# Second cross attention: rows normalised twice are written by the stage before, the query path goes first, and the last eight row tiles are finished as one group

## The chip, the cores and the metric

The kernel runs on one core of one Trainium2 chip. The core has five engines with queues of their own: TensorE (PE, with PEld for its weight loads), VectorE (DVE), ScalarE (ACT), GpSimd (POOL) and SyncE (SP, which here only issues DMAs). They meet through semaphores. The metric is the time of one execution on the device in microseconds (us), lower is better.

## The reference, cut to what matters

A decoder of two layers over 2048 rows of 256 features (two sequences of 1024). Each layer is an attention, a cross attention to 77 context rows per sequence, and a mixture of experts, and a layer norm over the 256 features follows each of the six. The change is in the second layer's cross attention and in what hands its input over:

```python
x = _layernorm(x + _L1_attn_ref(x, ...))          # stage before: slot_layers
x = _layernorm(x + _L1_xattn_ref(x, ctx_1024, ctx_1024, ...))

def _L1_xattn_ref(q, k, v, norm_w, norm_b, norm1_w, norm1_b, Wq, bq, Wk, bk, Wv, bv, Wo, bo):
    qn = layernorm(q, norm_w, norm_b)
    kn = layernorm(k, norm_w, norm_b)
    vn = layernorm(v, norm_w, norm_b)
    Q, K, V = (heads of qn @ Wq + bq, kn @ Wk + bk, vn @ Wv + bv)     # 16 heads of 16
    O = softmax(scale * Q K^T) V + Q
    out = transpose(0, 2, 1, 3) of O, then reshape to (b, l, 256)
    return layernorm(out, norm1_w, norm1_b) @ Wo + bo + out
```

So a row is normalised twice in a row: once as the output of the stage before, once as the query input. The transposition ahead of the reshape makes one output row out of pieces of 16 rows; the kernel calls its copies for that the regrouping.

## The kernel before, in words

The program is a chain of stages with a barrier over all engines between them: `window_attention`, `cross_attention` (layer 0), `moe` (layer 0), `slot_projections`, `causal_attention`, `slot_layers`, `cross_attention` (layer 1) and `moe` (layer 1). A tile is 128 rows; there are T = 16 tiles, TB = 8 to a sequence, and groups of G = 4 tiles. There is no scheduler: the order on each engine is the order in which the code issues, and semaphores hold an engine until another has counted far enough.

`slot_layers` ends with a loop over the 16 tiles (`pipeline(dve, T, G, ...)` and its like). In one step PE scores a tile (L2019), transposes the rows of the next (`turn_rows`, L2010), transposes probabilities (L2026) and multiplies with the values (L2033). DVE in a step: `add` and its `statistics` (L2089, L2059 to L2063), `norm_y` (L2098, which writes the finished tile into X), then `norm_z` (L2068, which writes `e_rows`, the input of PE's next L2010). POOL takes `power_y` (L2001) and then `add_z` (L1997). Its tensor `oflat` is `v_all`, which is free once a tile has been used.

`cross_attention` for layer 1 has four parts.

1. The lead-in. DVE takes the moments of X by groups of four tiles (`statistics`, L1175 to L1180), POOL raises the variance to the power -1/2 (L765) and normalises the four tiles (`normal`, L760) into `xg`, PE transposes them (`turn_x`, L868), DVE scales them out of PSUM (`turn_x_out`, L1190), PE multiplies with Wq (`project`, L878), ACT writes the queries (`project_out`, L1080), PE transposes them back (`turn_q`, L886) and ACT copies that to `o_all` (`turn_q_out`, L1091). Between these stand the context's keys and values (`turn_ctx`, `make_keys`, `make_values`, `place_values`, L932). The first score waits for all of it.
2. The loop over 16 tiles. PE: `score(s)` (L964), `turn(s-2)` (L973), `mix(s-2)` (L1007). DVE: the maxima of tile s (`half_maxima`, L1295, two halves), then `mix_out(s-3)`: reciprocal (L1305), product (L1307, which frees the bank that PE's next mix writes) and the addition to the query (L1313). ACT copies the scores (`copy_scores`, L1122), the transposed probabilities (L1098) and takes exponentials (L1126). POOL subtracts the maxima (`lower`, L776).
3. The regrouping (L673), 16 copies to a sequence. For sequence 0 POOL does all of them inside the loop. For sequence 1 they are done after the loop: POOL 11, ACT 3, DVE 2 (`POOLED`).
4. The output. For each regrouped tile r: transposition into bank 7 or 3 of PSUM (`turn_o`, L1022), ACT's copy (`turn_o_out`, L1131), product with Wo (`leave` on PE, L1030), DVE's `add` (L1336) with moments, POOL's power, DVE's `norm` (L1342). Sequence 0 goes through this within the loop's last steps (`LEAVES`), sequence 1 after the regrouping.

The lines of the program that decide these orders:

```python
                for s in range(T + 4):
                    if s < T:
                        for hi in range(2):
                            half_maxima(s, hi)
                    if 0 <= s - 3 < T:
                        mix_out(s - 3)
```

## Time and profile before

| what | value |
|---|---|
| time, median of 3 runs | 1868.35 us (1868.09 to 1868.67) |
| the profiled execution's own time | 1870.08 us |
| span of its profile | 1868.3 us |
| PE busy | 1536.5 us (82%) |
| DVE, ACT, POOL busy | 863.4, 694.6, 514.4 us |
| layer 1's cross attention, window 1284 to 1512 us | 228 us, PE busy 146.13 us, granted clock 0.81 |
| the loop of `slot_layers`, window 1154 to 1284 us | 130 us, PE busy 123.90 us, granted clock 1.00 |

The profile is one execution; the time around its span is 1.8 us, and it is 1.7 us above the median of the other runs. The granted clock is that of TensorE: 1.00 is 2.4 GHz and 0.50 is 1.2 GHz. In rows of the timeline the first number is the start in us from the span's start and the second the duration or, for merged instructions, the time from the first's start to the last's end; what stands in brackets is how long the engine had been idle and whom it waited for. Lines of one kernel are not those of the other: the changed file is longer.

### The profile page before, as it was taken

The page shows a single profiled execution, that of the slowest core. Times are in us where ns is not written, and L with a number is a line of the kernel's source. Part 1 is how long each engine was busy: PE and PEld are TensorE (multiplying, and loading weights), DVE is VectorE, ACT ScalarE, POOL GpSimd, SP SyncE. Part 2 cuts the span into 40 slices and gives each one's busy share as a digit, 9 for nine tenths or more (in the row PEclk, how much of TensorE's full clock was granted, in tenths as well). Part 3 has the DMA queues.
Part 4 walks back from the last instruction along what each step waited for, and adds up shares of the span by engine and source line. Part 5 has one row for each costly group of instructions (what it writes and reads, how often), then busy time and mean ns, then how long its engine had stood idle before and what let it go on. Part 6 is the DMA issues. An engine that isn't in the chain of part 4 may idle for free. (4 is left out here: it accounts for less than half of the span.)

```text
span 1868.3 us, 29313 instructions
## 1 busy us (share of the span) xinstructions
PE 1536.5 (82%) x9966; PEld 1166.7 (62%) x9966; DVE 863.4 (46%) x2096; ACT 694.6 (37%) x1103; POOL 514.4 (28%) x539
## 2 busy tenths in 40 slices
PE   7679839999991777499999877994788579999993
PEld 4458839999990555234444354763466369999993
DVE  3548743434434454376676245443335534233332
ACT  2125414343422333036666632220265122344442
POOL 3558553222121000300000011114446416032222
PEclk9879959999995888679999989997889779999997
DMA  9590152222224910622422060001000022123223
GB/s 310 178 331 2 57 191 47 38 38 38 38 29 127 337 57 34 108 29 45 61 36 36 2 259 1 1 0 31 1 1 1 1 108 104 47 49 50 47 49 104
DMA packets 102949, 141.15 MB, mean 76 GB/s; under 512 B 11196, under 2 KB 91018, under 8 KB 100490
## 3 DMA queue, kind: packets, MB, share of 16 engines
q1 hardware_dynamic: 88506, 120.59, 22.9%
q0 software_dynamic: 14304, 18.75, 6.0%
q8 instruction: 81, 1.33, 0.3%
q14 instruction: 58, 0.48, 0.1%
HBM read 73.25 MB, written 66.06 MB: 75 GB/s over the span
## 5 line engine op out<-in xcount | busy, mean ns | idle before, releaser
L2309 PE MATMUL ps<-m_rowsT,m_enterw 128*128 128x128 f32 x2496 | 297.3, 278 | 4.4 <-DVE m_rowsT L2420 4.4
L2309 PEld LDWEIGHTS ps<-m_rowsT,m_enterw 128*128 128x128 f32 x2496 | 289.4, 193 | 17.5 <-DVE m_rowsT L2424 10.1
L2319 PE MATMUL ps<-experts_w,m_hid 128*128 (+1 forms) x1064 | 245.4, 379 | 2.1 <-DVE m_out L2457 1.3
L2245 POOL DMA_INDIRECT sums<-m_out,m_rows x78 | 121.2, 1553 | 406.0 <-DVE m_out L2457 213.6
L1859 ACT ACTIVATE experts_w<-ps 128x512 f32<-128x512 f32 (+1 forms) x304 | 167.8, 574 | 150.1 <-PE ps L1821 109.3
L1890 DVE TENSOR_REDUCE t_nm<-ps 128x1 f32<-128x1024 f32 (+7 forms) x176 | 177.5, 1029 | 83.2 <-PE ps L1790 81.4
L2319 PEld LDWEIGHTS ps<-experts_w,m_hid 128*128 128x128 f32 x1064 | 194.8, 190 | 25.5 <-issue 2.9
L2364 ACT ACTIVATE m_enterw<-experts_w 128x2048 f32 x78 | 148.3, 1903 | 22.0 <-issue 20.3
L1789 PE MATMUL ps<-experts_w 96*128 96x512 bf16 (+3 forms) x384 | 108.2, 361 | 22.4 <-DMA experts_w<-k_parts 18.2
L2442 DVE TENSOR_TENSOR m_hid<-ps,m_gate 128x512 f32<-128x512 f32 x55 | 38.0, 691 | 191.1 <-ACT m_gate L2373 191.0
L1818 PE MATMUL ps<-experts_w 98*128 98x512 bf16 (+3 forms) x384 | 114.7, 333 | 6.4 <-ACT experts_w L1859 4.3
L2370 ACT ACTIVATE m_hid<-m_hid 128x1024 f32<-128x1024 f32 x39 | 41.2, 1057 | 172.0 <-DVE m_hid L2438 172.0
L2373 ACT ACTIVATE m_gate<-ps 128x512 f32<-128x512 f32 x55 | 32.8, 597 | 187.3 <-PE ps L2309 187.3
L2438 DVE TENSOR_TENSOR m_hid<-ps,m_b 128x1024 f32<-128x1024 f32 x39 | 47.8, 1225 | 108.8 <-PE ps L2309 108.8
L1007 PE MATMUL ps<-experts_w,x_pT 128*128 128x136 f32 x640 | 84.7, 289 | 8.1 <-DVE x_mixo L1307 8.1
L1007 PEld LDWEIGHTS ps<-experts_w,x_pT 128*128 128x128 f32 x640 | 79.5, 196 | 11.7 <-DVE x_mixo L1307 11.4
L776 POOL TENSOR_TENSOR x_att<-x_att,x_top 128x1232 f32<-128x1232 f32 x32 | 73.3, 2291 | 47.2 <-ACT x_att L1122 46.3
L1833 PE MATMUL ps<-experts_w,t_vq 128*32 128x512 f32 (+3 forms) x768 | 81.8, 498 | 0.2 <-ACT experts_w L1859 0.2
L1818 PEld LDWEIGHTS ps<-experts_w 98*128 98x128 bf16 x384 | 36.8, 98 | 71.8 <-ACT experts_w L1859 59.9
L2047 ACT ACTIVATE e_probs<-ps,e_nmax 128x256 f32<-128x256 f32 (+1 forms) x32 | 25.4, 794 | 137.9 <-DVE e_nmax L2078 137.9
L1789 PEld LDWEIGHTS ps<-experts_w 96*128 96x128 bf16 x384 | 32.6, 102 | 65.8 <-DVE t_nm L1890 33.7
L1758 POOL COPY t_vq<-v_all 128x128 f32<-128x128 f32 x32 | 9.5, 296 | 230.4 <-PE ps L1833 226.9
(391 smaller groups left out, 2701.0 us busy)
## 6 DMA issues: line engine op xcount, KB each, us to landing
queue_rows<-zeros SPq DMA_DIRECT2D x16, 2080.0 KB, 18.7
experts_w<-in_w_L SPq DMA_DIRECT2D x8, 2048.0 KB, 17.3
experts_w<-in_w_L SPq DMA_DIRECT2D x9, 1536.0 KB, 15.1
m_rows<-queue_rows SPq DMA_DIRECT2D x78, 130.0 KB, 2.1
experts_w<-q_parts SPq DMA_DIRECT2D x48, 128.0 KB, 4.8
experts_w<-k_parts SPq DMA_DIRECT2D x48, 128.0 KB, 8.2
m_enterw<-sums SPq DMA_DIRECT2D x8, 512.0 KB, 5.6
q_parts<-d_part_q SPq DMA_DIRECT2D x4, 768.0 KB, 3.7
```

Of the source, the lines that this page charges most:

```text
L776: pool.tensor_tensor(att[:, m, :, 0:S2], att[:, m, :, 0:S2], top[:, m, :].unsqueeze(2).broadcast_to((P, H, S2)), ALU.subtract).then_inc(lo ...
L1007: last = nc.tensor.matmul(ps[:, 6, v * VW:(v + 1) * VW], pT[:, n % 2, c, :], vblk[:, n // TB, v, c % CH, :], start=(c % CH == 0), stop=(c ...
L1789: last = nc.tensor.matmul(ps[:, at, off:off + hi - lo], qk[0:NR, h, t * P:w], kk[0:NR, h, lo:hi], start=True, stop=hi < w)
L1818: last = nc.tensor.matmul(ps[:, 4 + n % 2, k * w:(k + 1) * w], ks[q % SLOTS][0:NRS, h, t * P:(t + 1) * P], qs[q % SLOTS][0:NRS, h, lo:lo + w],
L1833: last = nc.tensor.matmul(ps[32 * h:32 * h + 32, 6 + half, lo:HALF], vq[q % NU][:, t, h, :], pT[:, (q * NGR + g) % NB, h, lo:HALF], start= ...
L1859: nc.scalar.activation(pT[:, (q * NGR + g) % NB, heads[0]:heads[-1] + 1, lo:HALF], ps[:, 4 + n % 2, 0:len(heads) * (HALF - lo)].rearrange( ...
L1890: nc.vector.tensor_reduce(nm[:, q % 2, heads[0]:heads[-1] + 1, t], src, AX.X, ALU.max, negate=True).then_inc(taken.sem, 1)
L2245: pool.indirect_dma_start(sums, bass.IndirectOffsetOnAxis(ap=rows[:, r % NB, :].bitcast(U32)[:, D:D + 1], axis=0), out[:, (lead + r) % 3, ...
L2309: last = nc.tensor.matmul(ps[:, 2 + 2 * m + c // 4, (c % 4) * P:(c % 4 + 1) * P], entering, row, start=(k == 0), stop=(k == DC - 1))
L2319: last = nc.tensor.matmul(ps[:, 1, 0:D], hid[:, n % 2, c * P:(c + 1) * P], leaving, start=(c == 0), stop=(c == FC - 1))
L2364: nc.scalar.activation(enterw[:, r % 2, :], W[:, bass.ds(e * WE, IN)], ACT.Copy).then_inc(weights_ready.sem, 1)
L2438: nc.vector.tensor_tensor(hid[:, m, :].rearrange("p (c q) -> p c q", c=FC), ps[:, 2 + 2 * m:4 + 2 * m, :].rearrange("p a (c q) -> p (a c) ...
```

## The change

- `slot_layers`: DVE's `norm_y` writes each tile twice, once normalised into X as before and once normalised twice into `v_all` (the second norm is folded into the scale: the variance is made into two values, `yvar`, and POOL's `power_y` takes both). `v_all` stays allocated until after the cross attention.
- Lead-in: the moments of X, POOL's powers and its 16 `tensor_scalar` are gone. PE's `turn_x` reads `v_all`. The order of PE and DVE is written anew so that the query path of groups 0 and 1 comes first, and the DMAs of `bq` and `Wq` come ahead of that of `ctx`.
- Loop: DVE does `mix_out(s - 3)` ahead of `half_maxima(s, ...)`.
- Regrouping of sequence 1: eight of the copies (of the first half, which needs only tiles 8 to 11) are done in the loop's steps 16 and 17 (POOL 6, ACT 2), the other eight after it (POOL 3, ACT 3, DVE 2).
- The last eight tiles: each has its own bank. DVE takes the eight input moments at once, POOL adds X by four tiles at a time, and output moments, powers and norms go by four tiles; the last norm is done by ACT.
- Buffers of layer 1 (`pT`, `mixo`, `oT`, `ctx`) move into other memory, and `zeros` is filled a second time in `slot_projections`, which its `clear` DMAs wait for.

```diff
@@ slot_layers
+                if out is None:
+                    nc.vector.tensor_scalar(yvar[:, m, 0:1], ymv[:, m, 1:2], 1e-5, None, ALU.add)
+                    nc.vector.tensor_scalar(yvar[:, m, 1:2], ymv[:, m, 1:2], 1.0 + 1e-5, 1e-10, ALU.mult, ALU.add).then_inc(var.sem, 1)
...
             def norm_y(n, m):
                 done(dve, y_rs, n)
-                nc.vector.tensor_scalar(flat[:, bass.ds(n * XW, D)], y[:, m, :], ymv[:, m, 0:1], yrstd[:, m:m + 1], ALU.subtract, ALU.mult)
+                nc.vector.tensor_scalar(flat[:, bass.ds(n * XW, D)], y[:, m, :], ymv[:, m, 0:1], yrstd[:, m, 0:1], ALU.subtract, ALU.mult)
+                nc.vector.tensor_scalar(oflat[:, bass.ds(n * D, D)], y[:, m, :], ymv[:, m, 0:1], yrstd[:, m, 1:2], ALU.subtract, ALU.mult)
@@ cross_attention
-            xg = o_all[:, 2 * G:4 * G, :].rearrange("p (m g) d -> p m g d", m=2)
...
-        LEAVES = [] if first else [(13, 0), (14, 1), (15, 2), (15, 3), (16, 4), (16, 5), (17, 6), (17, 7), (18, 8), (18, 9)]
+        LEAVES = [] if first else [(13, 0), (14, 1), (15, 2), (15, 3), (16, 4), (16, 5), (17, 6), (17, 7), (18, 8)]
...
-            def normal(g):
-                pool.wait_ge(rs.sem, g + 1)
-                if g >= 2:
-                    pool.wait_ge(x_turned.sem, g - 1)
-                for j in range(G):
-                    t = g * G + j
-                    last = pool.tensor_scalar(xg[:, g % 2, j, :], X[:, t, :], mv[:, t, 0:1], rstd[:, t:t + 1], ALU.subtract, ALU.mult)
-                last.then_inc(x_ready.sem, 1)
...
+                    if s in (T, T + 1):
+                        regroup_first(1, 0, range(BY_POOL[0] // 2 * (s - T), BY_POOL[0] // 2 * (s - T + 1)))
+                regroup_first(1, 1, range(8, 8 + BY_POOL[1]))
+                grouped(pool, 1)
+                add_last(0)
+                power(o_var, TB + 1, omv, orstd, P, slice(TB, T)).then_inc(o_rs.sem, 1)
+                add_last(1)
+                for g in range(2):
+                    power(last_var, g + 1, mv, rstd, P, slice(g * G, (g + 1) * G)).then_inc(last_rs.sem, 1)
...
+                for n in range(TB + 1):
+                    if n:
+                        leave(LAST[n - 1])
+                    if n < TB:
+                        turn_o(LAST[n])
...
                 for s in range(T + 4):
+                    if 0 <= s - 3 < T:
+                        mix_out(s - 3)
                     if s < T:
                         for hi in range(2):
                             half_maxima(s, hi)
-                    if 0 <= s - 3 < T:
-                        mix_out(s - 3)
...
+                leave(TB + 1, 0, TB)
+                o_moments_last()
+                add_last(0)
+                add_last(1)
+                for g in range(2):
+                    lean_last(g)
```

PE's queue in the lead-in of layer 1's cross attention, before (`experts_w` in the first row is `xg`, and `x_pT` in L878 the scaled transposition):

```order
L868 MATMUL ps<-ident,experts_w 128x128 x8
L896 MATMUL ps<-ident,x_ctx 128x77 x4
L868 MATMUL ps<-ident,experts_w 128x128 x8
L903 MATMUL ps<-x_ctxT,x_Wk 128x154 x4
L878 MATMUL ps<-x_pT,x_Wq 128x512 x4
L910 MATMUL ps<-x_Wv,x_ctxT 77x256 x4
L886 MATMUL ps<-ident,experts_w 128x128 x8
L868 MATMUL ps<-ident,experts_w 128x128 x8
L878 MATMUL ps<-x_pT,x_Wq 128x512 x4
```

and in the changed kernel:

```order
L870 MATMUL ps<-ident,v_all 128x128 x16
L880 MATMUL ps<-experts_w,x_Wq 128x512 x4
L888 MATMUL ps<-ident,experts_w 128x128 x8
L870 MATMUL ps<-ident,v_all 128x128 x8
L880 MATMUL ps<-experts_w,x_Wq 128x512 x4
L898 MATMUL ps<-ident,experts_w 128x77 x4
L888 MATMUL ps<-ident,experts_w 128x128 x8
L870 MATMUL ps<-ident,v_all 128x128 x8
L905 MATMUL ps<-x_ctxT,x_Wk 128x154 x4
```

The transpositions of X now stand without POOL's tiles ahead of them, and each projection is followed at once by the transposition of its own queries (L888), with the context behind.

DVE's queue in one step of the loop over tiles, before:

```order
L1295 TENSOR_REDUCE x_top<-ps 128x8 x2
L1305 RECIPROCAL x_inv<-ps 128x16
L1307 TENSOR_TENSOR x_mixo<-ps,x_inv 128x256
L1313 TENSOR_TENSOR experts_w<-experts_w,x_mixo 128x256
L1295 TENSOR_REDUCE x_top<-ps 128x8 x2
```

and in the changed kernel:

```order
L1331 RECIPROCAL x_inv<-ps 128x16
L1333 TENSOR_TENSOR experts_w<-ps,x_inv 128x256
L1339 TENSOR_TENSOR v_all<-v_all,experts_w 128x256
L1321 TENSOR_REDUCE x_top<-ps 128x8 x2
L1331 RECIPROCAL x_inv<-ps 128x16
```

The rows repeat in the same cycle; what moved is where a step begins: an output of the tile three back (L1331 to L1339) comes ahead of the maxima of tile s, not behind them.

POOL's queue from the last steps of the loop to the stage's end in the changed kernel (L681 is the regrouping, L800 the addition of four tiles):

```order
L681 COPY experts_w<-v_all 32x32x16 x3
L786 TENSOR_TENSOR x_yrstd<-x_ymv,x_half 128x1
L681 COPY experts_w<-v_all 32x32x16 x3
L800 TENSOR_TENSOR X<-X,experts_w 128x4x256
L766 TENSOR_TENSOR x_orstd<-x_omv,x_half 128x8
L800 TENSOR_TENSOR X<-X,experts_w 128x4x256
L766 TENSOR_TENSOR x_rstd<-x_mv,x_half 128x4 x2
```

Before, 11 copies stood behind the last `x_yrstd` of sequence 0, and eight rounds of two powers and one addition behind them; now 3 copies stand there, and five instructions behind them.

## Rows read from the trace of the kernel before

**Rows 1.** Waits of PE, window 1284 to 1352: us in total, times, longest.

```profile
PE ps L868 <- POOL experts_w L760: 32.6, 3, 20.8
...
PE ps L878 <- DVE x_pT L1190: 1.1, 1, 1.1
```

**Rows 2.** Timeline of the lead-in, window 1276 to 1358.

```profile
1284.46 1.40 DVE L1175 BATCH_NORM_STATS2 x_stats<-X 128x6 f32<-128x256 f32 x4
...
1286.83 0.43 SPq L694 DMA_DIRECT2D x_Wq<-in_L_xattn_Wq  x1
...
1299.95 1.97 PE L868 MATMUL ps<-ident,experts_w 128*128 128x128 f32 x8 [20.84 <-POOL experts_w L760]
...
1302.03 1.53 DVE L1190 TENSOR_SCALAR x_pT<-ps,x_norms 128x512 f32<-128x512 f32 x2 [4.42 <-PE ps L868]
...
1352.35 0.81 PE L964 MATMUL ps<-x_keys,experts_w 32*128 32x154 f32 x16
```

**Rows 3.** DMA issues, window 1284 to 1300: KB, us from issue to landing.

```profile
x_Wq<-in_L_xattn_Wq SPq DMA_DIRECT2D x1, 256.0 KB, 3.0
```

**Rows 4.** Timeline of the third group's projection, window 1276 to 1358.

```profile
1335.72 3.60 PE L878 MATMUL ps<-x_pT,x_Wq 128*128 128x512 f32 x8
...
1340.67 1.09 PE L886 MATMUL ps<-ident,experts_w 128*128 128x128 f32 x8 [0.24 <-ACT experts_w L1080]
```

**Rows 5.** Waits of PE in the loop, window 1352 to 1470.

```profile
PE ps L1007 <- DVE x_mixo L1307: 7.5, 13, 0.6
```

**Rows 6.** Timeline of one step of the loop, window 1405 to 1455.

```profile
1411.49 0.81 PE L964 MATMUL ps<-x_keys,experts_w 32*128 32x154 f32 x16
...
1412.37 1.50 DVE L1295 TENSOR_REDUCE x_top<-ps 128x8 f32<-128x616 f32 x2 [2.72 <-PE ps L964]
...
1414.59 2.58 PE L1007 MATMUL ps<-experts_w,x_pT 128*128 128x136 f32 x20 [0.58 <-DVE x_mixo L1307]
...
1415.31 2.27 POOL L776 TENSOR_TENSOR x_att<-x_att,x_top 128x1232 f32<-128x1232 f32 x1 [3.34 <-ACT x_att L1122]
```

**Rows 7.** The step before it, with POOL's copies, same window.

```profile
1406.51 2.87 POOL L673 COPY experts_w<-experts_w 32x512 f32<-32x512 f32 x4
...
1409.02 0.63 DVE L1313 TENSOR_TENSOR experts_w<-experts_w,x_mixo 128x256 f32<-128x256 f32 x1
```

**Rows 8.** Timeline of the regrouping and the last eight tiles, window 1455 to 1532.

```profile
1470.40 6.05 POOL L673 COPY experts_w<-experts_w 32x512 f32<-32x512 f32 x8
...
1478.94 0.69 PE L1022 MATMUL ps<-ident,experts_w 128*128 128x128 f32 x2 [10.84 <-POOL experts_w L673]
...
1484.94 0.42 PE L1022 MATMUL ps<-ident,experts_w 128*128 128x128 f32 x2
...
1486.80 0.38 PE L1022 MATMUL ps<-ident,experts_w 128*128 128x128 f32 x2
...
1507.89 0.41 DVE L1342 TENSOR_SCALAR X<-x_y,x_ymv,x_yrstd 128x256 f32<-128x256 f32 x1 [0.67 <-POOL x_yrstd L785]
```

**Rows 9.** One window there: busy us of five engines, granted clock, DMA, GB/s.

```profile
1496.00:1500.00 4.00, 3.20 (x8) 1.82 (x8) 2.80 (x9) 0.38 (x1) 1.79 (x3) 0.50 0.00 0
```

**Rows 10.** Timeline of the loop of slot_layers, steps from 1223, 1231 and 1240.

```profile
1223.55 0.41 DVE L2098 TENSOR_SCALAR X<-e_y,e_ymv,e_yrstd 128x256 f32 x1
...
1231.53 0.41 DVE L2098 TENSOR_SCALAR X<-e_y,e_ymv,e_yrstd 128x256 f32 x1
...
1232.28 0.91 DVE L2068 TENSOR_SCALAR e_rows<-v_all,e_mv,e_rstd 128x256 f32 x1 [0.34 <-issue]
1232.32 0.72 POOL L1997 TENSOR_TENSOR X<-X,v_all  x1
...
1240.03 0.41 DVE L2098 TENSOR_SCALAR X<-e_y,e_ymv,e_yrstd 128x256 f32 x1
...
1240.36 0.41 DVE L2068 TENSOR_SCALAR e_rows<-v_all,e_mv,e_rstd 128x256 f32 x1
...
1240.92 0.14 PEld L2010 LDWEIGHTS ps<-ident,e_rows 128*128 128x128 f32 x1 [0.24 <-DVE e_rows L2068]
```

More of the change, by code:

```diff
@@ L664, in leave_bank @@
         def leave_bank(r):
-            return 3 if r >= TB and r % 2 and not first else 7
+            return 7 if first or r < TB else LAST.index(r)
         def regroup(copy, b, piece):
@@ L700, in _ @@
                     load(norms[:, n, :], a[L + name], loaded_q)
+            load(bqk[:, 0, :], a[L + "bq"], loaded_q)
+            if not first:
+                weight("Wq", loaded_q)
             load(ctx[:, :, :], a["ctx_1024"].rearrange("b s d -> s b d"), loaded_kv)
-            load(bqk[:, 0, :], a[L + "bq"], loaded_q)
-            weight("Wq", loaded_q)
+            if first:
+                weight("Wq", loaded_q)
             weight("Wk", loaded_kv)
@@ L935, in _ @@
             turn_x(0)
-            turn_ctx()
-            turn_x(1)
-            make_keys()
-            project(0)
-            make_values()
-            for g in range(1, NG):
-                if not first:
-                    turn_q(g - 1)
-                if g + 1 < NG:
-                    turn_x(g + 1)
-                project(g)
-                if g == 1 and not first:
-                    sum_wo()
-                if g >= 2:
-                    place_values(g - 2)
-            if not first:
-                turn_q(NG - 1)
-            place_values(2)
-            place_values(3)
+            if first:
+                turn_ctx()
+                turn_x(1)
+                make_keys()
+                project(0)
+                make_values()
+                for g in range(1, NG):
+                    if g + 1 < NG:
+                        turn_x(g + 1)
+                    project(g)
+                    if g >= 2:
+                        place_values(g - 2)
+                place_values(2)
+                place_values(3)
+            else:
+                turn_x(1)
+                project(0)
+                turn_q(0)
+                turn_x(2)
+                project(1)
+                turn_ctx()
+                turn_q(1)
+                turn_x(3)
+                make_keys()
+                project(2)
+                make_values()
+                turn_q(2)
+                sum_wo()
+                project(3)
+                place_values(0)
+                turn_q(3)
+                for u in range(1, 4):
+                    place_values(u)
             pe.wait_ge(q_out.sem, NG)
@@ L1128, in turn_o_out, with regroup_act, norm_last @@
             def turn_o_out(r):
[L1129 to L1131 removed]
+                n = r if first or r < TB else TB + LAST.index(r)
+                act.wait_ge(o_turned.sem, n + 1)
+                reach(act, wo_done, n - 1)
+                nc.scalar.activation(oT[:, n % 2, :, :].rearrange("p k q -> p (k q)"), ps[:, leave_bank(r), 0:D], ACT.Copy).then_inc(oT_out.sem, 1)
+            def regroup_act(h, pieces):
+                act.wait_ge(q_added.sem, TB + h * G + G)
+                act.wait_ge(scored.sem, T)
+                for piece in pieces:
+                    regroup(lambda dst, src: nc.scalar.activation(dst, src, ACT.Copy), 1, piece).then_inc(by_act.sem, 1)
+            def norm_last(g):
+                act.wait_ge(last_lean.sem, g + 1)
+                for n in range(g * G, (g + 1) * G):
+                    nc.scalar.activation(X[:, TB + n, :], ylast[:, n, :], ACT.Identity, scale=rstd[:, n:n + 1], bias=lean[:, n:n + 1])
             for g in range(NG):
@@ L1264, in _ @@
                 last.then_inc(wo_scaled.sem, 1)
-                dve.drain()
-                statistics(X, P, range(3 * G, 4 * G), mv)
-            turn_x_out(2)
-            if not first:
+                dve.wait_ge(rs.sem, 1)
+                for b in range(B):
+                    last = nc.vector.tensor_scalar(ctx[:, b, :], ctx[:, b, :], cmv[0:S2, b, 0:1], crstd[0:S2, b:b + 1], ALU.subtract, ALU.mult)
+                last.then_inc(ctx_ready.sem, 1)
+                turn_x_out(2)
+                turn_ctx_out()
+                turn_x_out(3)
+                keys_out()
+                values_out()
                 wo_out()
-            dve.wait_ge(consts.sem, 1)
-            place_out(0)
-            turn_x_out(3)
+                place_out(0)
             for u in range(1, 4):
```

217 lines of the change are left out of this document (118 added, 99 removed).

## The prediction

> **What bounds the kernel now.** I read the page's busy shares first: PE is at work for most of the span, so time can only come from stretches where PE stands still or runs slowly. The windows say that of the 228 us of the second cross attention PE is busy for 146; the loop of `slot_layers` ahead of it has 124 of 130 at full clock and is bound by PE. So I asked in each part of the cross attention for whom PE waits.
>
> In the lead-in the waits of PE are nearly all for POOL's normalised tiles: 32.6 us in three waits, the longest 20.8 [rows 1]. That one began before the stage; of its 20.84 up to 1299.95 only 15.7 lie behind 1284.3, where the stage starts [rows 2]. So 15.7 + (32.6 - 20.8) = 27.5 us, and 1.1 more for DVE's `x_pT` [rows 1]. The whole lead-in lasts from 1284.3 to the first score at 1352.35, 68 us [rows 2]. In the loop over tiles PE's mix waits 13 times for the product that frees its bank, 7.5 us in all [rows 5], 0.58 in the step shown [rows 6]. Behind the loop PE waits 10.84 for POOL's copies, until 1478.94, and the last eight tiles take until 1507.89 + 0.41 = 1508.3, 29.4 us [rows 8], with PE at half clock where it works in short pieces [rows 9].
>
> **The change, part by part.** The sum is made against the profiled execution's own 1870.08.
>
> *Lead-in.* Gone are the waits of 27.5 + 1.1. What is late next is `Wq`, because DVE's `turn_x_out` now waits for it: before, its DMA was issued at 1286.83 [rows 2] and landed after 3.0 [rows 3]. With the context's load behind it, it goes one place earlier, 0.43 by the duration of that row, so it lands at 1289.4; DVE needs 1.53 for the first scaled group [rows 2], to 1290.9. PE has done its 16 transpositions at 1284.3 + 2 x 1.97 = 1288.2 [rows 2] and waits 2.75. Then there are hand-overs that other work covered before: projection, ACT, transposition back, ACT, and the bank for the next transpositions. One costs 1340.67 - (1335.72 + 3.60) = 1.35 where nothing stands between [rows 4]; the new order has four such places with nothing between, 5.4. One restart from a long wait at half clock goes: eight transpositions took 1.97 after it [rows 2], four pairs at full clock 4 x 0.38 [rows 8], so -0.5. Sum: -28.6 + 2.75 + 5.4 - 0.5 = **-21.0**. Bounds: three more hand-overs behind DVE at 1.35 give -17; two of the four covered by the context's work give -24. That DVE and POOL have less to do costs or gives nothing by itself; they idle there.
>
> *Loop.* The product comes ahead of the maxima, so the 7.5 us of rows 5 are free at best. But the addition to the query behind it and POOL's long subtraction (2.27 us [rows 6]) change their places: the maxima start 0.47 later in a step (0.88 behind the score before [rows 6], 1.35 after reciprocal, product and addition), the subtraction, which comes 2.94 behind the maxima [rows 6], likewise, and reaches into the next step, where the addition stands about 1.0 behind the score. Two engines at SBUF at once do hold one another up here: an addition beside POOL's copies took 0.63 and ended 0.27 behind the copies' end at 1409.38 [rows 7]; a `norm_z` (L2068) that began 0.04 ahead of POOL's addition took 0.91 where its like takes 0.41, and ended behind it [rows 10]. I take 0.35 of the 0.58 in 13 steps: **-4.5**; -7.5 if nothing meets, -1 if the addition waits to the subtraction's end each time.
>
> The Trainium skill says in SBUF — State Buffer, section "SBUF: two separate sides", that VectorE and GpSimd arbitrate for one pair of ports, that a VectorE operation with two SBUF inputs against a GpSimd operation that reads SBUF locks it for the whole instruction, and that the one that comes second is fully blocked. By that rule the addition would wait whenever the subtraction reaches into its place, the loop would give -1 in place of -4.5, and the time would be 1837.0. The blocks in rows 7 and 10 agree with it in size, but the one in rows 10 held up the engine that had begun first.
>
> *Regrouping of sequence 1.* Before, POOL made 8 copies of the first half in 6.05 us from 1470.40, and three more; PE resumed at 1478.94 [rows 8]. Eight copies now lie in steps 16 and 17, where DVE and POOL have no new tile; the three cost the same as before. 8 x 0.756 = 6.05, with the hand-over to the second half **-6.2**, and the bounds are -5 (ACT's copies slow the exponentials' place) and -7.
>
> *Last eight.* PE starts at half clock: two tiles took 6.0 us (1478.94 to 1484.94), the third 1.86 (1484.94 to 1486.80), with transpositions of 0.42 and 0.38 in place of 0.69 [rows 8]. With its own bank for each tile nothing but ACT's copy stands between: 6.0 + 6 x 1.86 = 17.2. Then DVE's last addition, 0.5; statistics of four tiles, 1.40 by the four of L1175 [rows 2], and aggregation 0.7; the power, 0.67 for one column [rows 8], 1.0 for four; hand-over 0.2; scale and shift for ACT 1.1; four norms on ACT. An ACT norm has no row; DVE's takes 0.41 [rows 8]; between 4 x 0.41 and twice that I take 2.1. Together 24.2 against 29.4: **-5.2**. Bounds: -7 if the powers come free, +1.6 if the clock stays low.
>
> *`slot_layers`.* Twelve times DVE writes one tile more ahead of `norm_z`, whose rows PE's next weight load takes. In its kind of queue one costs 1240.36 - 1240.03 = 0.33 [rows 10], with the second variance some 0.4. `norm_z` now ends 0.4 later; PE's weight load came 0.15 behind its end (1240.92 against 1240.77), of which nothing is waiting beyond a usual gap of 0.24 [rows 10]. PE has its matmuls of the tile before to finish, so this is mostly covered, but `norm_z` also comes near POOL's `add_z` (L1997), 0.79 behind `norm_y`. Where the two met, the next step came 8.50 later in place of 7.98 [rows 10], so 0.5 a time. I take three such meetings of twelve, 1.5, and 0.5 for the stage's end, where the double write of the last tiles lies on the path: **+2.0**. Bounds +0.5 and +6.5 (all twelve).
>
> *The rest.* Moved buffers, and the second filling of `zeros` in `slot_projections`, where SP issues other loads before it clears: nothing. Without that cover the filling costs less than 1 us.
>
> Sum: -21.0 - 4.5 - 6.2 - 5.2 + 2.0 = -34.9, so 1870.08 - 34.9 = 1835.2 for an execution like the profiled one, which lay 1.7 above the median: **1833.5**.
>
> **Rivals.**
> 1. `norm_z` meets POOL in all twelve steps: +6.5 in place of +2.0, 1838.0. For it speaks that its new place lies within 0.1 us of POOL's start; against it, that a later start of POOL's power, which now takes two columns, moves `add_z` as well. 0.12.
> 2. POOL's subtraction blocks the addition to the query in every step: 1837.0, as above. Rows 7 speak for it; that the blocks seen were 0.2 and 0.5 long, not 2, against. 0.10.
> 3. The clock stays low through the last eight tiles: 6 x (3.0 - 1.86) = 6.8 more, 1840.3. Rows 9 show 0.50 in that part; but there PE waited for banks that are now its own. 0.10.
> 4. Nothing meets in the loop and two hand-overs are covered: -3.0 and -3.0, 1827.5. For it speaks that POOL loses all work in the lead-in. 0.12.
> 5. The lead-in is held by transfers in place of POOL: the keys need `ctx` and `Wk`, now behind `Wq`; a context path that ends 5 us late gives 1838.5. Against it: a load of 256 KB landed 3.0 after its issue [rows 3]. 0.06.
> 6. Slower: the double write in `slot_layers`, bound by PE, pushes back each of twelve steps. To cost more than the 36.9 that the rest gives and 3.7 beyond, it must hold a step up by (36.9 + 3.7) / 12 = 3.4 us. The worst in rows 10 is 0.5. 0.02.
> 7. The change moves nothing: PE waits for the queries in the new lead-in as long as for POOL before, because the chain through ACT, not POOL's tiles, set the end. Rows 1 have no wait for ACT near that size. 0.02.
>
> **How the numbers follow.** The forecast as costed has 0.46 and its own range 1829 to 1838, from the half-way ends of the terms. Rivals 1 to 3 and 5 end above it, at 1837 to 1840.3, rival 4 below at 1827.5. The range 1824 to 1842 takes all of these in with some 1.7 us for how executions differ, and leaves out rivals 6 and 7 and the tails, less than 2 in 10; a narrower one would cut off rival 3 or 4. A measurement of this kernel can tell 0.2%, 3.7 us, from no change. All cases but 6 and 7 lie beyond that: faster 0.96, same 0.02, slower 0.02.
>
> **What would show it.** In the changed profile PE should wait for no POOL tile between 1284 and the first score, which should come near 1331; one wait of some 2.7 for `x_pT` after `Wq`, and four of about 1 for ACT. In the loop PE's wait for the product should be gone and the period near 5.3; an addition to the query of 1 us or more beside POOL's subtraction would show rival 2. PE should resume some 2 us behind the loop, eight rounds should end 24 us later, and the granted clock there should be above 0.8. In `slot_layers` `norm_z` rows of 0.9 would show rival 1. I would be wrong by more than the range if the first score comes after 1340, or if a wait for `Wo`, the context or a barrier fills the lead-in.

## The result, and the profile after

The changed kernel takes 1833.52 us in the median (four runs, 1832.65 to 1833.82) against 1868.22 for the kernel before beside it; the ratio is 0.9817 with a 95% interval of 0.9805 to 0.983. That is 34.7 us less. Timed again later, beside three of the experiments, it took 1836.56 (1834.35 to 1838.01), ratio 0.9839 (0.9824 to 0.9854), 31.1 less than the kernel before beside it (1867.64). So 3 us between two such timings mean nothing, and below I read differences of that size from the rows of a stage and not from the time. The profiled execution took 1832.65, its span is 1830.9; that is 37.4 below the profiled execution before.

The stages by the same marks in both profiles, us:

| stretch | before | after | difference | term of the prediction |
|---|---|---|---|---|
| `slot_layers`, from the third transposition of its loop to the next stage's first DMA | 123.09 | 124.10 | +1.0 | +2.0 |
| lead-in, to the first score | 68.14 | 46.75 | -21.4 | -21.0 |
| loop, first score to last addition to the query | 114.16 | 110.37 | -3.8 | -4.5 |
| last addition to PE's next transposition | 12.43 | 6.10 | -6.3 | -6.2 |
| last eight tiles | 29.36 | 23.94 | -5.4 | -5.2 |
| sum | | | -35.9 | -34.9 |

The remaining -1.5 lies outside: the stages ahead of `slot_layers`, which the change leaves alone but for a hidden filling, were 2.3 shorter in this execution, the mixture of experts behind and the barrier 0.8 longer. The third and fourth rows of the table meet at the last addition to the query, which in the kernel before is

```profile
1466.51 0.42 DVE L1313 TENSOR_TENSOR experts_w<-experts_w,x_mixo 128x256 f32<-128x256 f32 x1
```

*Lead-in.* The waits of PE between the stage's start and the first score (us in total, times, longest):

```profile
PE ps L880 <- DVE experts_w L1217: 3.0, 1, 3.0
PE ps L888 <- ACT experts_w L1097: 2.7, 3, 1.4
PE ps L870 <- ACT v_all L1106: 2.6, 2, 1.3
PE ps L934 <- DVE experts_w L1257: 1.8, 2, 0.9
```

Against [rows 1] POOL is gone; 10.1 us of waits are left. PE was busy for 36.57 us in the new lead-in and for 36.77 in the old, so all that changed is how long it stood. The timeline shows where:

```profile
1282.97 3.65 PE L870 MATMUL ps<-ident,v_all 128*128 128x128 f32 x16 [6.02 <-PEq L2680]
...
1285.19 0.44 SPq L702 DMA_DIRECT2D x_Wq<-in_L_xattn_Wq  x1
...
1287.95 2.97 DVE L1217 TENSOR_SCALAR experts_w<-ps,x_norms 128x512 f32<-128x512 f32 x4 [4.69 <-DMA x_Wq<-in_L_xattn_Wq]
...
1289.62 6.40 PE L880 MATMUL ps<-experts_w,x_Wq 128*128 128x512 f32 x8 [3.01 <-DVE experts_w L1217]
...
1297.38 1.10 PE L888 MATMUL ps<-ident,experts_w 128*128 128x128 f32 x8 [1.36 <-ACT experts_w L1097]
...
1299.78 1.09 PE L870 MATMUL ps<-ident,v_all 128*128 128x128 f32 x8 [1.30 <-ACT v_all L1106]
...
1329.67 1.41 PE L980 MATMUL ps<-x_keys,experts_w 32*128 32x154 f32 x16
```

PE starts at once on the tiles that `slot_layers` left, stands 3.01 until `Wq` has landed and DVE has scaled, and then pays 1.30 to 1.36 for each of three hand-overs to ACT with nothing between. A fourth, at the second group's queries, costs 1.09: there the context's transposition (L898) stands between L880 and L888. The projection behind the wait runs at half clock (0.50 from 1289 to 1293): 6.40 for what takes 3.60 in [rows 4].

*Loop.* One step of the timeline (to be held against [rows 6]):

```profile
1353.47 2.27 POOL L777 TENSOR_TENSOR x_att<-x_att,x_top 128x1232 f32<-128x1232 f32 x1 [2.92 <-ACT x_att L1137]
...
1354.38 0.81 PE L980 MATMUL ps<-x_keys,experts_w 32*128 32x154 f32 x16
...
1354.83 0.42 DVE L1333 TENSOR_TENSOR experts_w<-ps,x_inv 128x256 f32<-128x256 f32 x1
...
1355.34 0.68 DVE L1339 TENSOR_TENSOR v_all<-v_all,experts_w 128x256 f32<-128x256 f32 x1
...
1355.94 1.49 DVE L1321 TENSOR_REDUCE x_top<-ps 128x8 f32<-128x616 f32 x2
...
1359.58 0.81 PE L980 MATMUL ps<-x_keys,experts_w 32*128 32x154 f32 x16
```

PE's wait for the product is gone; in its place the mix (L1023) waits for ACT's copy of the transposed probabilities, 12 times and 3.5 us in all. A step is 5.19 (1354.38 to 1359.58) in place of 5.61. The addition to the query (L1339) takes 0.68 in place of 0.42: POOL's subtraction runs until 1353.47 + 2.27 = 1355.74, and the addition ends at 1356.02.

*Last eight tiles.* Timeline, against [rows 8]:

```profile
1440.04 0.43 DVE L1339 TENSOR_TENSOR v_all<-v_all,experts_w 128x256 f32<-128x256 f32 x1
...
1446.14 0.69 PE L1038 MATMUL ps<-ident,experts_w 128*128 128x128 f32 x2 [4.55 <-POOL experts_w L681]
...
1452.13 0.39 PE L1038 MATMUL ps<-ident,experts_w 128*128 128x128 f32 x2
...
1453.96 0.38 PE L1038 MATMUL ps<-ident,experts_w 128*128 128x128 f32 x2
...
1463.28 0.48 DVE L1399 SCALAR_TENSOR_TENSOR x_att<-ps,x_orstd,X 128x256 f32<-128x256 f32 x1 [1.34 <-PE ps L1047]
...
1466.04 4.04 ACT L1158 ACTIVATE X<-x_att,x_lean,x_rstd 128x256 f32<-128x256 f32 x8 [3.98 <-DVE x_lean L1412]
```

Two tiles at half clock take 6.0, the others 1.83 each; the last addition begins 17.14 behind PE's restart, and 6.8 later ACT has normalised the eighth tile (1470.08). Of these 6.8, ACT starts 2.76 behind the last addition's start and its eight norms take 4.04: the first four do not begin before the last tile's statistics are done, since DVE issues the first group's shift (L1412) only behind them.

*`slot_layers`.* The double write (L2167, L2168) in the one step of twelve in which `norm_z` (L2137) met POOL's addition (L2061):

```profile
1229.27 0.41 DVE L2167 TENSOR_SCALAR X<-e_y,e_ymv,e_yrstd 128x256 f32 x1
...
1229.44 0.81 POOL L2065 TENSOR_TENSOR e_yrstd<-e_yvar,e_half 128x2 f32<-128x2 f32 x1 [6.47 <-DVE e_yvar L2130]
1229.60 0.41 DVE L2168 TENSOR_SCALAR v_all<-e_y,e_ymv,e_yrstd 128x256 f32 x1
...
1230.22 0.72 POOL L2061 TENSOR_TENSOR X<-X,v_all  x1
1230.24 0.85 DVE L2137 TENSOR_SCALAR e_rows<-v_all,e_mv,e_rstd 128x256 f32 x1 [0.24 <-issue]
...
1231.15 0.44 PE L2074 MATMUL ps<-ident,e_rows 128*128 128x128 f32 x2 [0.34 <-DVE e_rows L2137]
```

The kernel before had one such meeting among these steps too [rows 10]. From the third transposition to the last the loop lasts 96.33 in place of 96.19.

### The profile page after: what moved, and what is told of

Read it like the earlier page. It is cut to its first block and busy times, and to the rows that moved or that the text cites. A ratio compares the mean times of both kernels' runs of the same rounds, so it can differ in the third digit from the quotient of the medians.

```text
span 1830.9 us, 29188 instructions
## 1 busy us (share of the span) xinstructions
PE 1531.4 (84%) x9966; PEld 1164.9 (64%) x9966; DVE 855.7 (47%) x2073; ACT 701.2 (38%) x1113; POOL 487.3 (27%) x500
## 5 line engine op out<-in xcount | busy, mean ns | idle before, releaser
L1555 PE MATMUL ps<-experts_w,d_hT 128*128 128x256 f32 x192 | 55.5, 450 | 17.2 <-ACT d_hT L1594 17.2
L2379 PE MATMUL ps<-m_rT,experts_w 128*128 128x128 f32 x512 | 63.1, 284 | 0.0
```

The costliest lines, as they stand in the source:

```text
L1555: last = nc.tensor.matmul(banks(m)[:, s * N:(s + 1) * N], hT[:, m % R, k, :], kT[:, s, k, :], start=(k == 0), stop=(k == DC - 1))
L2379: last = nc.tensor.matmul(ps[:, 2 + 2 * m + c // 4, (c % 4) * P:(c % 4 + 1) * P], entering, row, start=(k == 0), stop=(k == DC - 1))
```

## The experiments

All are the changed kernel with one edit unless said otherwise. A time is the median of at least four runs.

**Order of the loop, from both sides.** First the old order put back (`loop_old`):

```diff
-                    if 0 <= s - 3 < T:
-                        mix_out(s - 3)
                     if s < T:
                         for hi in range(2):
                             half_maxima(s, hi)
+                    if 0 <= s - 3 < T:
+                        mix_out(s - 3)
```

> The changed kernel with the old order of VectorE in the loop over tiles (maxima ahead of the product). The profiles say that the new order shortened the way from the first score to the last addition to the query from 114.16 to 110.37, 3.8 us. If the order on VectorE is what did it, the period goes back from 5.19 to 5.61, PE's waits for the product (13 times 0.58) come back and the time is 1833.5 + 3.8 = 1837.3. If it was something else (the free POOL, the moved buffers), the period stays 5.19 and the time 1833.5.

Measured 1840.03 (1835.05 to 1842.12), ratio 0.9851 (0.9827 to 0.9876). The period is 5.61 again, and PE's wait is back, by the waits of PE in the loop:

```profile
PE ps L1023 <- DVE experts_w L1333: 7.5, 13, 0.6
```

From the first to the last of the 16 scores it takes 84.12, the changed kernel 80.32: exactly the 3.8. The profile lost more, because the stretch from the last score to the last addition took 32.88 in place of 30.05, which is the clock (last section). Then the new order in the kernel before and nothing else:

> The kernel before with the new order of VectorE in the loop and nothing else of the change. The same edit seen from the other side: if its worth does not hang on the rest, the period is 5.19, the addition to the query takes 0.68 and the time is 3.8 below the kernel before, 1864.4. If it needs the rest, no change.

Measured 1864.48 (1858.97 to 1866.81), ratio 0.9976 (0.9964 to 0.9989), 4.0 below the 1868.5 beside it. Scores 79.95 from first to last against 83.75 before: 3.8 again. The order's worth does not hang on the rest of the change.

**What holds the addition up.** Two edits that leave the order of the product and the maxima. In `query_late` the addition moves out of `mix_out` and behind the maxima:

```diff
-                    nc.vector.tensor_tensor(o_all[:, n, :], o_all[:, n, :], mixo[:, m, :], ALU.add).then_inc(q_added.sem, 1)
...
                     if s < T:
                         for hi in range(2):
                             half_maxima(s, hi)
+                    if 0 <= s - 3 < T:
+                        add_query(s - 3)
```

> The changed kernel with the addition to the query moved behind the maxima of the same step, where POOL's subtraction has ended; reciprocal and product stay ahead. Theory (POOL's subtraction holds the addition up, and the addition delays the maxima): the addition takes 0.42 in place of 0.68, the maxima start 0.26 + 0.34 earlier in a step, the period falls from 5.19 to about 4.95, 13 steps give 2.5 to 3 us more: 1830.8. Rival (TensorE or ScalarE bounds the step by now): the addition is shorter and the period stays 5.19, 1833.5. Second rival (the addition meets the next thing, POOL's copies): some steps get longer, 1834 to 1835.

Measured 1830.6 (1826.51 to 1831.07), ratio 0.9799 (0.9778 to 0.982). A step of the timeline:

```profile
1367.46 2.27 POOL L777 TENSOR_TENSOR x_att<-x_att,x_top 128x1232 f32<-128x1232 f32 x1 [2.50 <-ACT x_att L1137]
...
1368.40 0.81 PE L980 MATMUL ps<-x_keys,experts_w 32*128 32x154 f32 x16
...
1369.28 1.51 DVE L1321 TENSOR_REDUCE x_top<-ps 128x8 f32<-128x616 f32 x2
...
1370.88 0.43 DVE L1340 TENSOR_TENSOR v_all<-v_all,experts_w 128x256 f32<-128x256 f32 x1
```

The maxima stand 0.88 behind the score (1.56 in the changed kernel), the addition takes 0.43, and the period is 4.77, in the steps with POOL's copies too (5.50 in the changed kernel), where the addition now takes 0.58 to 0.62 in place of 0.98. From the first to the last score it takes 75.38, 4.9 less than the changed kernel and more than the 2.5 to 3 expected; the whole loop got only 2.84 shorter, since the stretch behind the last score took 32.15 in place of 30.05, again the clock. In `lower_half` the order stays, and POOL's instruction is made short by leaving out half of the heads:

```diff
-                pool.tensor_tensor(att[:, m, :, 0:S2], att[:, m, :, 0:S2], top[:, m, :].unsqueeze(2).broadcast_to((P, H, S2)), ALU.subtract).then_inc(lowered.sem, 1)
+                hh = H if first else H // 2
+                pool.tensor_tensor(att[:, m, 0:hh, 0:S2], att[:, m, 0:hh, 0:S2], top[:, m, 0:hh].unsqueeze(2).broadcast_to((P, hh, S2)), ALU.subtract).then_inc(lowered.sem, 1)
```

> The changed kernel, in which POOL subtracts the maxima from half of the heads only (left out: the subtraction in the other eight heads, whose exponentials are then taken of the scores as they are). The order on VectorE stays that of the changed kernel. Theory (POOL's subtraction, still running, holds up the addition to the query): POOL's instruction takes about 1.15, has ended before the addition comes, the addition takes 0.42 in all steps and the period falls from 5.19 to 4.93, 13 x 0.26 = 3.4: 1830.1. Rival (the addition takes 0.68 because of something on VectorE): 0.68 and 5.19 stay, 1833.5.

Measured 1831.07 (1828.96 to 1832.15), ratio 0.9803 (0.9788 to 0.9818), against 1836.56 for the changed kernel timed beside it. Timeline:

```profile
1365.35 1.23 POOL L778 TENSOR_TENSOR x_att<-x_att,x_top 128x616 f32<-128x616 f32 x1 [3.72 <-ACT x_att L1138]
...
1366.26 0.81 PE L981 MATMUL ps<-x_keys,experts_w 32*128 32x154 f32 x16
...
1367.21 0.43 DVE L1340 TENSOR_TENSOR v_all<-v_all,experts_w 128x256 f32<-128x256 f32 x1
1367.56 1.50 DVE L1322 TENSOR_REDUCE x_top<-ps 128x8 f32<-128x616 f32 x2
...
1371.20 0.81 PE L981 MATMUL ps<-x_keys,experts_w 32*128 32x154 f32 x16
```

VectorE's queue is what it was, only POOL's instruction ends at 1366.58, ahead of the addition, and the addition takes 0.43 and the period is 4.94. The whole loop is 3.6 shorter (106.76 against 110.37). So it is POOL's running subtraction that makes the addition long, and the addition delays the maxima: 0.25 a step. The Trainium skill (SBUF — State Buffer, section "SBUF: two separate sides") states that a VectorE operation with two SBUF inputs and a GpSimd operation that reads SBUF exclude each other for a whole instruction. That agrees with both runs and with the end of the addition 0.28 behind POOL's in the changed kernel.

**Lead-in: removal or order?** In `lead_old` PE and DVE take the lead-in in the order of before, with POOL's tiles and the moments of X still gone and the DMAs in their new order:

```diff
+                turn_ctx()
                 turn_x(1)
+                make_keys()
                 project(0)
-                turn_q(0)
-                turn_x(2)
-                project(1)
-                turn_ctx()
-                turn_q(1)
-                turn_x(3)
-                make_keys()
...
                 make_values()
...
+                for g in range(1, NG):
+                    turn_q(g - 1)
+                    if g + 1 < NG:
+                        turn_x(g + 1)
+                    project(g)
...
```

> The changed kernel with the old order of the lead-in on PE and DVE (context second, its statistics on DVE ahead of the first scaled group), while POOL's 16 normalisations and the moments stay away. It splits the lead-in's gain (68.14 to 46.75 from the stage's first DMA to the first score, 21.4) into removal and order. In the old profile the context was ready at about 1297.6, 13.4 behind the stage's start, and PE went on at 1299.95; the later waits for POOL made 11.8. If both matter: about 14 us come from POOL's tiles and 7 from the order, lead-in 54, time 1833.5 + 7 = 1840.5. Rival (POOL's tiles were all of it): 46.8 and 1833.5. Rival (the order was nearly all of it): over 60 and 1848.

Measured 1834.77 (1832.4 to 1835.29), ratio 0.9821 (0.9803 to 0.984): no difference to the changed kernel that the times can tell. The lead-in takes 49.58, so 18.6 of the 21.4 come from what this run keeps of the change, above all that POOL's tiles are gone, and only 2.8 from the order on PE and DVE; I had expected 7 for the order. Waits of PE in the lead-in:

```profile
PE ps L898 <- DVE experts_w L1284: 10.4, 1, 10.4
...
PE ps L870 <- ACT v_all L1105: 2.6, 2, 1.3
PE ps L880 <- DVE experts_w L1216: 1.0, 1, 1.0
PE ps L934 <- DVE experts_w L1256: 0.9, 1, 0.9
PE ps L888 <- ACT experts_w L1096: 0.5, 2, 0.2
```

The waits are 15.4 in all against 10.1, most of it one wait for the context. But PE is busy for 34.09 in place of 36.57, with the same matmuls: here the first projection takes 3.60, and in the changed kernel 6.40 at half clock. And its waits at L888, L880 and L934 sum to 2.4 in place of 7.5, because `Wq` lands during the wait for the context and the context's products lie between. What my 7 left out is that cover.

**Where `Wq` stands in SP's queue.** `wq_first`:

```diff
-                for n, name in enumerate(("norm_w", "norm_b", "norm1_w", "norm1_b")):
+                for n, name in enumerate(("norm_w", "norm_b")):
                     load(norms[:, n, :], a[L + name], loaded_q)
+                weight("Wq", loaded_q)
+                for n, name in enumerate(("norm1_w", "norm1_b"), 2):
+                    load(norms[:, n, :], a[L + name], loaded_o)
             load(bqk[:, 0, :], a[L + "bq"], loaded_q)
-            if not first:
-                weight("Wq", loaded_q)
```

> The changed kernel with the DMA of Wq third in SP's queue, behind the two loads of norm_w and norm_b, and the loads of norm1_w, norm1_b and bq behind it. PE waits 3.01 for DVE's scaled group, which waited for Wq. If the wait is the issue place of Wq, Wq goes 1.4 earlier (three places of some 0.45) and the lead-in is 1.4 shorter: 1832.1. Rival: bq, now behind Wq, lands last and gives 0.4 back: 1832.5. Rival: transfers share and Wq lands as late as before: 1833.5.

Measured 1831.71 (1830.52 to 1834.6), ratio 0.9813 (0.9794 to 0.9831). The lead-in takes 45.78, 1.0 less; the times can't tell that apart. DVE now waited for `bq`, the second case named; PE's wait is 2.13 in place of 3.01.

**Regrouping behind the loop.** `regroup_late`:

```diff
-        BY_POOL, BY_ACT, BY_DVE = (6, 3), (2, 3), 2
+        BY_POOL, BY_ACT, BY_DVE = (8, 3), (0, 3), 2
...
-                    if s in (T, T + 1):
-                        regroup_first(1, 0, range(BY_POOL[0] // 2 * (s - T), BY_POOL[0] // 2 * (s - T + 1)))
+                regroup_first(1, 0, range(BY_POOL[0]))
...
-                    if s == T + 1:
-                        regroup_act(0, range(BY_POOL[0], 8))
```

> The changed kernel with the first half of sequence 1 regrouped by POOL behind the loop, 8 + 3 copies as before the change. Theory: 8 copies of 0.756 are back on the path, 6.1 us: 1839.6, and 12 us between the last addition and PE's next transposition in place of 6.10. Rival: the early copies cost the loop's last steps something by holding DVE up, so that less is lost: 1837 to 1838.

Measured 1841.08 (1839.6 to 1843.56), ratio 0.986 (0.9841 to 0.9879). The distance from the last addition to PE's transposition is 11.36 in place of 6.10, 5.3 of the 6.1; 1.7 more came from the stretch between the last score and the last addition (31.72 against 30.05), again the clock. The kernel before has 12.43 there and not 11.36: its last product of sequence 0 (L1030, from 1466.03) takes 2.07 at half clock (0.50 from 1466 to 1468), and POOL's copies wait for what follows it; here and in `before_loop_new`, which has 11.44, it takes 1.13.

**The second write.** `one_write`:

```diff
-                nc.vector.tensor_scalar(oflat[:, bass.ds(n * D, D)], y[:, m, :], ymv[:, m, 0:1], yrstd[:, m, 1:2], ALU.subtract, ALU.mult)
...
-                    src = X[:, g * G + j, :] if first else xn[:, g * G + j, :]
+                    src = X[:, g * G + j, :]
```

> The changed kernel without the second write of norm_y in slot_layers; the transpositions of the cross attention read X, so rows are normalised once and not twice (left out: the second norm, which on a row of variance one is close to the identity). It measures what the double write costs. The profiles give 0.14 in the loop and 0.87 at the stage's end against the kernel before, with the larger power and the second variance still here: I expect 0.3 less at the end and at most 0.1 in the loop, 1833.1. If norm_z is pushed into POOL's addition by the second write (rival 1), several us come back: 1829 to 1831.

Measured 1834.25 (1828.85 to 1834.36), ratio 0.9825 (0.9808 to 0.9842): nothing that the times show. From the first load of `slot_projections` to the next stage it took 689.29 in place of 690.57. Of the 1.3, 0.7 lie at the stage's end, where I had expected 0.3, and 0.6 in the loop (95.77 against 96.33 from the third transposition to the last), where I had expected 0.1 at most: `norm_z` took 0.41 in all steps of the loop here, so the one meeting with POOL is gone. Rival 1 is excluded: there are no several us to win.

**The half clock behind a wait.** `warm` (left in addition: matmuls whose result is not used):

```diff
                 turn_x(1)
+                for n in range(3):
+                    nc.tensor.matmul(ps[:, 6, :], ident[:, :], xn[:, 0:2, :].rearrange("p t d -> p (t d)"), start=True, stop=True)
                 project(0)
...
             if not first:
+                for n in range(5):
+                    nc.tensor.matmul(ps[:, 5, :], ident[:, :], wo[:, :, :].rearrange("p k n -> p (k n)"), start=True, stop=True)
                 for n in range(TB + 1):
```

> The changed kernel with extra matmuls whose result nobody reads, in the two places where PE waits and then works at half clock: three of 512 columns ahead of the first projection, where PE waits 3.01 for DVE, and five ahead of the last eight tiles, where it waits 4.55 for POOL. If the idle time is what leaves PE at half clock, the projection takes 3.6 in place of 6.40 (-2.8), the first two of the last tiles 1.86 in place of 3.0 each (-2.3): 1828.4. Rival: the clock does not come back in that time, and the extra work ends behind what PE waited for: 1833.5 to 1834.5.

Measured 1830.59 (1829.42 to 1832.2), ratio 0.9799 (0.9783 to 0.9816). Both places of the timeline:

```profile
1291.71 3.60 PE L880 MATMUL ps<-experts_w,x_Wq 128*128 128x512 f32 x8
...
1441.74 4.45 PE L1080 MATMUL ps<-experts_w,ident 128*128 128x512 f32 x10
1447.42 0.44 PE L1040 MATMUL ps<-ident,experts_w 128*128 128x128 f32 x2 [1.23 <-POOL experts_w L681]
...
1449.30 0.38 PE L1040 MATMUL ps<-ident,experts_w 128*128 128x128 f32 x2
```

The first projection (L880) takes 3.60 in place of 6.40, and the first of the last tiles 1.88 in place of 3.0; the last eight take 21.64 in place of 23.94. The time alone, 2.9 below the first result, would not show it. The granted clock just behind PE's restart, in the changed kernel and then here (windows; it is the third number from the right):

```profile
1446.14:1450.14 4.00, 3.18 (x8) 1.91 (x8) 3.52 (x17) 0.69 (x2) 2.56 (x2) 0.50 0.00 0
```

```profile
1446.00:1450.00 4.00, 1.98 (x9) 1.16 (x8) 2.53 (x8) 0.67 (x2) 3.57 (x3) 1.00 0.00 0
```

In the lead-in 2.5 of it still stood when the third group's transposition began, but only 1.15 arrived at the first score. The difference is in these rows, ahead of which PE had waited for ACT as in the changed kernel, where the transpositions take 1.09 and the keys 1.22:

```profile
1307.34 1.97 PE L870 MATMUL ps<-ident,v_all 128*128 128x128 f32 x8 [1.30 <-ACT v_all L1110]
...
1309.10 1.92 PE L905 MATMUL ps<-x_ctxT,x_Wk 128*128 128x154 f32 x8
```

The clock, kept up at the start, fell here instead (0.64 from 1306 to 1310).

**The last norms.** `norm_split`:

```diff
-                for n in range(g * G, (g + 1) * G):
+                for n in range(g * G, (g + 1) * G - 2 * g):
                     nc.scalar.activation(X[:, TB + n, :], ylast[:, n, :], ACT.Identity, ...)
...
+                for n in range(TB - 2, TB):
+                    nc.vector.tensor_scalar(X[:, TB + n, :], ylast[:, n, :], mv[:, n, 0:1], rstd[:, n:n + 1], ALU.subtract, ALU.mult)
```

> The changed kernel, in which VectorE does the last two of the eight last norms and ScalarE six. At the end ScalarE's four norms take about 2.1 with nobody beside it. If they are the path to the stage's end, two fewer give 1.0: last eight 22.9 in place of 23.94, 1832.5. Rival: VectorE's two end no earlier, since it has the shift to make first: 1833.5.

```profile
1466.09 0.48 DVE L1399 SCALAR_TENSOR_TENSOR x_att<-ps,x_orstd,X 128x256 f32<-128x256 f32 x1 [1.34 <-PE ps L1047]
...
1468.85 3.06 ACT L1158 ACTIVATE X<-x_att,x_lean,x_rstd 128x256 f32<-128x256 f32 x6 [3.98 <-DVE x_lean L1412]
```

Measured 1834.9 (1834.27 to 1836.29), ratio 0.9829 (0.9814 to 0.9844), against 1836.56 beside it. From the last addition's start to ACT's end it is 1471.91 - 1466.09 = 5.82, in the changed kernel 1470.08 - 1463.28 = 6.80: the 1.0 expected, which the times don't tell from nothing. The last eight tiles as a whole take 23.55 and not the 22.9 expected, because here the third round ran at half clock too (0.50 from 1452 to 1456) and took 2.42 in place of 1.83. ACT's first norm still waits for the shift that DVE issues behind the second group's statistics, so all the norms stand behind the last tile.

**Again, and together.** The unaltered kernel once more, and the four edits that shortened their own rows (addition late, `Wq` early, extra matmuls, here two in the lead-in, and the split norms):

> The changed kernel once more, unaltered, on the same chip as the three others of this call. Expected 1833.5; the profile of every stage as in the first one, and single executions up to 5 us below, as the kernel before shows them too (1863 and 1868). If the first result was lucky, it comes out 2 us or more higher.

> Everything that helped by itself: addition to the query behind the maxima (-2.9 by its time), Wq early with fewer loads ahead (-1.4 by its lead-in), extra matmuls in two waits (-2.9 by its time), VectorE's two last norms (-1.0 expected). If they add up: 1833.5 - 8 = 1825.5. Wq earlier and the extra matmuls share the first wait of the lead-in, which leaves less of it: 1826.5. Rival (one disturbs another): 1829 or more.

The first gave 1836.56, as told above, 3 us higher than expected, with each part of the cross attention within 0.1 us of its first profile (lead-in 46.72, loop 110.45, last eight 23.96). Its profiled execution, 1834.35, is 1.7 above the first; 1.0 of that lies ahead of the loop of `slot_layers`, and where the rest of the 3 us lies no profile shows. `best` gave 1824.95 (1819.05 to 1825.38), ratio 0.9767 (0.9752 to 0.9782), the fastest kernel of the case, 11.6 below the changed kernel beside it and 8.6 below its first result. Not all of that is the four edits'. From the cross attention's first DMA to its last norm the profile takes 181.45 against 187.22 in `changed_again`, 5.8 less; 4.5 more lie ahead of the loop of `slot_layers`, where nothing was edited. So the edits are worth some 6 us in the rows, not the 7 to 8 expected. One of its pieces was cut too long:

```profile
1434.04 6.41 PE L1081 MATMUL ps<-experts_w,ident 128*128 128x512 f32 x10
...
1438.84 2.71 DVE L1391 BATCH_NORM_STATS2 x_stats<-experts_w 128x6 f32<-128x256 f32 x8 [1.46 <-POOL experts_w L681]
...
1440.29 0.38 PE L1041 MATMUL ps<-ident,experts_w 128*128 128x128 f32 x2
```

The regrouping is complete at 1438.84, where DVE starts, but here the five extra matmuls ran at half clock and held PE until 1440.29: 1.5 us given away, against 4.45 for the same five in `warm`, where PE had worked at full clock just ahead of them (the product there took 1.13, here 2.07).

## Why the prediction was right, step by step

The forecast of 1833.5 met 1833.52, but by luck to that digit: the kernel's own two medians lie 3 apart. What counts are the terms.

*Lead-in, -21.0 forecast, -21.4 measured.* The removal of POOL's wait was right. The pieces were off a little and made up for one another. The wait for `Wq` was 3.0 (2.75), and the four hand-overs that I had counted cost 1.36 + 1.30 + 1.09 + 1.30 = 5.05 (5.4). Smaller waits, which I had left out on both sides, were 2.7 in the old lead-in and 2.1 in the new one (0.24 at L888, 1.8 at L934). Together 28.6 + 2.7 - 10.1 = 21.2, and 0.2 of busy time. The restart at half clock, which I took to be gone, only moved to the projection (6.40), and `warm` shows it. `lead_old` adds what the sum could not tell: the new order is worth 2.8 of it.

*Loop, -4.5 forecast, -3.8 measured.* The mechanism was right in both halves: the worth of the order is shown from both sides by `loop_old` and `before_loop_new` (3.8 each between the first and the last score), and the collision with POOL's subtraction by `query_late` and `lower_half`. I took 0.35 of 0.58 a step; the step fell by 0.42, but in the steps with POOL's copies only by 0.11 (5.50), since the addition took 0.98 there. Rival 2, the block in every step, came true in kind and not in price: it begins when the addition starts, 0.40 ahead of the subtraction's end, and so costs 0.26 and not 2.

*Regrouping, -6.2 forecast, -6.3 measured.* The mechanism was right, the size in part luck: `regroup_late` gives back 5.3, less than the 6.05 of the eight copies, and some 1.0 of the old 12.43 came from a product at half clock that the sum did not know of.

*Last eight, -5.2 forecast, -5.4 measured.* PE's part was as worked out, 17.14 (17.2). For the rest, 6.8 (7.0), the total was right and the path was not: I had 4.9 from the last addition to ACT's first norm and then 2.1 for four norms; it was 2.76, and then 4.04 for all eight, since the first four waited too. Rival 3 did not come true: the granted clock was 0.50 in the first 4 us, 0.73 in the next four and 1.00 from there on. No run separates what the banks gave from what the work by groups gave.

*`slot_layers`, +2.0 forecast, +1.0 measured.* This term was mis-sized. I took three meetings with POOL for 1.5; there was one, as before, and the loop is 0.14 longer. POOL's power on two columns takes 0.71 to 0.93 in place of some 0.65 to 0.71 and keeps `add_z` mostly 0.95 behind `norm_y`, and `norm_z`, now 0.65 behind it, mostly starts 0.3 ahead of `add_z`. The loop of `one_write`, without any meeting, is 0.56 shorter, near the 0.5 of the forecast for one; it was the number of meetings that was off. The end cost 0.87, not 0.5: there the second variance, the longer power and the second write stand one behind the other.

## What to carry to other kernels

When a loop on an in-order engine has one instruction that frees a bank and one that feeds the next stage, look which of its others can go behind both: the addition to the query had no waiter in its step, and stood where it met another engine. A stage's lead-in is often bound by one producer; take that away first: the order of what is left was worth 2.8 of 21.4 here. Price a stall by the rows at the clock that follows it, not by its length alone.

## What was not expected of the hardware

The stretch from the last score to the last addition, nearly the same code in all, took 30.05 to 30.41 in the profiles of both kernels, `changed_again`, `lead_old` and `lower_half`, and 31.7 to 32.9 in the nine others. Where it is longer, one or two groups in it are slow. Such a group is an output tile's transposition behind a wait of 1.5 us, the ten transpositions of probabilities, the mixing, and the product of the output tile. In the changed kernel the transpositions take 1.04 + 0.44 and the mixing 2.48; in a slow group the transpositions take 2.3 to 2.4 and the mixing 2.6 to 4.2, or (`norm_split`, `regroup_late`) the mixing alone takes 4.1 to 4.2. The windows around such a group, in the changed kernel and in `loop_old`:

```profile
1429.00:1433.00 4.00, 3.01 (x25) 2.80 (x26) 3.41 (x10) 1.85 (x4) 3.27 (x5) 1.00 0.01 4
```

```profile
1435.00:1439.00 4.00, 3.66 (x18) 3.45 (x19) 3.10 (x10) 1.89 (x4) 3.34 (x6) 0.57 0.02 4
```

The granted clock is 1.00 in one and 0.57 in the other, with the same work and the same waits ahead of it. A slow group costs 1.0 to 2.6 us. Most kernels with a slow group differ from the changed one only by edits elsewhere, and no run here says how they set it. It is a good part of why `loop_old` and `regroup_late` cost more in their profiles than by their mechanism. The first three steps of the loop differ in the same way: 14.6 us at a granted clock of 0.55 in the changed kernel, 12.8 at 0.73 in `one_write`, `wq_first` and `warm`. So in these three some 1.8 us gained at the loop's start stand against some 2.5 lost at its end.

Single executions of one kernel lie up to 8 us apart (`before_loop_new`, 1858.97 to 1866.81; the kernel before, 1862.73 to 1869.7), and the profiles of `one_write` and `best` show the stages ahead of the loop of `slot_layers` shorter by 3.5 to 4.0 us than the changed kernel's, where nothing was edited. What sets that stays open.
